# An expert up projection with W1 as the stationary operand, W1 fetched once per block, in an attention and mixture-of-experts layer

## The diff under test

- `up` turns round: a 128 x 128 piece of W1 is the stationary operand and the 128 columns of `xsT` move. The 4 matmuls of 512 columns become 16 of 128 (two pieces of the contraction for each of eight pieces of F), and the result has F on the partitions, as the down projection wants it. The 8 transpositions and both copies of `hbT` go.
- b1 is now a number per partition, so it goes into ACT's silu as its bias: 8 activations of 128 columns out of PSUM in place of DVE's two adds and ACT's two silus. DVE copies the block's eight bias columns (`b1_col`). All b1 and bs1 are fetched as 72 rows, transposed once by PE and copied by ACT (`bias_t`) in the second stage.
- W1 (1 MB) is fetched once per block, into one of four buffers, by ACT, three blocks ahead; the first three by SP in the second stage. SP fetches W2 alone with an expert.
- The rows `xs` have eight buffers in place of four, and their fetch waits for the add of block i - 5.
- The lists are written out for all 39 blocks, without a loop.

The attention's instructions are the same.

```diff
@@ -60,6 +60,9 @@
+        NF = F // P
+        bias_t = sb("bias_t", [P, NE + 1, NF], F32)
+        b1_all, bs1c = bias_t[:, 0:NE, :], bias_t[:, NE, :]
...
         out_f = out.rearrange("b s c -> (b s) c")
         out_v = out.rearrange("b (t p) c -> p (b t) c", p=P)
         qo.close()
 
-        we1 = sb("we1", [P, 2, KC, F], F32)
+        U = 4
+        w1b = sb("w1b", [P, U, KC, F], F32)
         we2 = sb("we2", [P, 2, NF, C], F32)
         r = ExitStack()
         zT_hi = sb("zT_hi", [P, KC, TILES * P], F32R, r)
...
-        bs1c = sb("bs1c", [P, NF], F32, r)
+        brows = w1b[0:(NE + 1) * NF, U - 1, 0, 0:P]
         bs2_bc = sb("bs2_bc", [P, C], F32, r)
...
-        b1_bc, b2_bc = stage[:, 0, :].rearrange("p (s n) -> p s n", s=2), stage[:, 1, :].rearrange("p (e n) -> p e n", e=NE)
-        s.update({n: sem(n) for n in ("b2in", "we_in")})
+        b2_bc = stage[:, 1, :].rearrange("p (e n) -> p e n", e=NE)
+        s.update({n: sem(n) for n in ("b1in", "b1_t", "b1_ready", "b2in", "we_in", "ebready")})
+        w1_in = [sem(f"w1_in{i}") for i in range(U)]
 
         def load_expert(sp, e):
-            sp.dma_start(we1[:, e % 2, :, :], w1[e].rearrange("(k p) n -> p k n", p=P)).then_inc(s["we_in"], 16)
             sp.dma_start(we2[:, e % 2, :, :], w2[e].rearrange("(k p) n -> p k n", p=P)).then_inc(s["we_in"], 16)
 
-        def load_b1(sp, e):
-            sp.dma_start(b1_bc[:, e % 2, :], b1[e:e + 1, :].broadcast_to([P, F])).then_inc(s["we_in"], 16)
+        def load_w1(eng, i, u):
+
+            e = eng.value_load(ebi[0:1, 0, bass.ds(i, 1)], min_val=0, max_val=NE - 1)
+            eng.dma_start(w1b[:, u, :, :], w1[bass.ds(e, 1), :, :].rearrange("a (k p) n -> p (a k) n", p=P)).then_inc(w1_in[u], 16)
         zbanks = [bank_q, bank_k, bank_m, bank_o]
 
         with nc.Block() as block:
...
-                    load_b1(sp, e)
                 sp.dma_start(b2_bc[:, :, :], b2.rearrange("(a e) c -> a e c", a=1).broadcast_to([P, NE, C])).then_inc(s["b2in"], 16)
-                sp.wait_ge(s["we_in"], 48 * 2)
+                sp.wait_ge(s["we_in"], 16 * 2)
                 sp.wait_ge(s["b2in"], 16)
+                sp.wait_ge(s["ebready"], 1)
+                for i in range(3):
+                    load_w1(sp, i, i)
                 with sp.Fori(0, G) as g:
 
                     sp.wait_ge(s["ysum"], 1 + 2 * g + 2)
...
-                act.dma_start(bs1c[:, :], bs1.rearrange("(a p) -> p a", p=P), allow_slow_non_contiguous=True).then_inc(s["bsin"], 16)
+                act.dma_start(brows[0:NE * NF, :], b1.rearrange("e (f p) -> (e f) p", p=P)).then_inc(s["b1in"], 16)
+                act.dma_start(brows[NE * NF:, :], bs1.rearrange("(a p) -> a p", p=P)).then_inc(s["b1in"], 16)
                 act.dma_start(bs2_bc[:, :], bs2.rearrange("(a n) -> a n", a=1).broadcast_to([P, C])).then_inc(s["bsin"], 16)
...
                 nc.scalar.activation(rt["p"][:, :, :], rt["d"][:, :, :], ACT.Exp).then_inc(s["rexp"], 1)
-                act.wait_ge(s["bsin"], 32)
+                act.wait_ge(s["b1_t"], 1)
+                nc.scalar.activation(bias_t[:, :, :], bank_t[1][:, 0:(NE + 1) * NF], ACT.Copy).then_inc(s["b1_ready"], 1)
+                act.wait_ge(s["b1_ready"], 1)
                 def shared(g):
...
+                pe.wait_ge(s["b1in"], 32)
+                nc.tensor.transpose(bank_t[1][:, 0:(NE + 1) * NF], brows, ident[0:(NE + 1) * NF, 0:(NE + 1) * NF]).then_inc(s["b1_t"], 1)
 
                 def prefix():
+                    pe.wait_ge(s["b1_ready"], 1)
...
-        U = 4
-
         e_ = ExitStack()
-        xs = sb("xs", [P, U, ROW], F32, e_)
+        XU = 8
+        xs = sb("xs", [P, XU, ROW], F32, e_)
         xsT = sb("xsT", [P, 2, KC, P], F32, e_)
-        hb = sb("hb", [P, 2, F], F32, e_)
-        hbT = sb("hbT", [P, NF, P], F32, e_)
+        hbT = sb("hbT", [P, 2, NF, P], F32, e_)
+        b1_col = sb("b1_col", [P, 2, NF], F32, e_)
...
-        LOOP = (NBLK - 3) // U
-        def steps(eng, step):
-
-            with eng.Fori(0, LOOP) as j:
-                for u in range(U):
-                    step(U * j + u, u, U, j)
-            for i in range(U * LOOP, NBLK):
+        s.update({n: sem(n) for n in "we_ready xsT_p xsT_c g1 b1_c hsilu g2 yadd yw_s added nopped".split()})
+        xs_in = [sem(f"xs_in{i}") for i in range(XU)]
+        bank_h, bank_x, bank_y = bank_s, bank_q, bank_m
+
+        def steps(step):
+            for i in range(NBLK):
                 step(i, i % U, NBLK - 1 - i, i // U)
 
...
                     load_expert(sp, e)
-                    load_b1(sp, e)
-                    sp.wait_ge(s["we_in"], 48 * (e + 1))
+                    sp.wait_ge(s["we_in"], 16 * (e + 1))
...
-                def load(i, u):
-                    act.dma_start(xs[:, u, :], slots[bass.ds(i * P, P), :]).then_inc(xs_in[u], 16)
+                def load(i):
+                    if i >= XU:
+                        act.wait_ge(s["added"], 16 * (i - XU + 2))
+                    act.dma_start(xs[:, i % XU, :], slots[i * P:(i + 1) * P, :]).then_inc(xs_in[i % XU], 16)
 
                 def silu(i, u):
+                    act.wait_ge(s["b1_c"], i + 1)
                     for h in range(2):
-                        act.wait_ge(s["hbias"], 2 * i + h + 1)
-                        hv = hb[:, u % 2, h * 512:(h + 1) * 512]
-                        nc.scalar.activation(hv, hv, ACT.Silu).then_inc(s["hsilu"], 1)
+                        act.wait_ge(s["g1"], 2 * i + h + 1)
+                        for c in range(NF // 2):
+                            f = h * NF // 2 + c
+                            last = nc.scalar.activation(hbT[:, u % 2, f, :], bank_h[h][:, c * P:(c + 1) * P], ACT.Silu,
+                                                        bias=b1_col[:, u % 2, f:f + 1])
+                        last.then_inc(s["hsilu"], 1)
 
                 def rows_t(i, u):
                     act.wait_ge(s["xsT_p"], i + 1)
                     nc.scalar.activation(xsT[:, u % 2, :, :], bank_x[:, 0:KC * P], ACT.Copy).then_inc(s["xsT_c"], 1)
 
                 def step(i, u, left, turn):
-                    act.wait_ge(s["hT_p"], 2 * i + 1)
-                    nc.scalar.activation(hbT[:, 0:NF // 2, :], bank_hT[0][:, :], ACT.Copy).then_inc(s["hTc_act"], 1)
                     if left >= 1:
                         silu(i + 1, u + 1)
                     if left >= 2:
                         rows_t(i + 2, u + 2)
                     if left >= 3:
 
-                        act.wait_ge(s["added"], 16 * (i + 1))
-                        load(i + 3, (u + 3) % U)
+                        load(i + 3)
+                        load_w1(act, i + 3, (u + 3) % U)
                 for i in range(3):
-                    load(i, i)
+                    load(i)
                 rows_t(0, 0)
                 silu(0, 0)
                 rows_t(1, 1)
-                steps(act, step)
+                steps(step)
 
...
                 def bias(i, u):
-                    slot = dve.value_load(ebi[0:1, 1, bass.ds(i, 1)], min_val=0, max_val=1)
-                    for h in range(2):
-                        dve.wait_ge(s["g1"], 2 * i + h + 1)
-                        nc.vector.tensor_tensor(hb[:, u % 2, h * 512:(h + 1) * 512], bank_h[h][:, :],
-                                                b1_bc[:, bass.ds(slot, 1), h * 512:(h + 1) * 512].rearrange("p a n -> p (a n)"),
-                                                ALU.add).then_inc(s["hbias"], 1)
+                    e = dve.value_load(ebi[0:1, 0, bass.ds(i, 1)], min_val=0, max_val=NE - 1)
+                    nc.vector.tensor_copy(b1_col[:, u % 2, :], b1_all[:, bass.ds(e, 1), :].rearrange("p a f -> p (a f)")).then_inc(s["b1_c"], 1)
 
                 def step(i, u, left, turn):
-                    dve.wait_ge(s["hT_p"], 2 * i + 2)
-                    nc.vector.tensor_copy(hbT[:, NF // 2:, :].rearrange("p f q -> p (f q)"), bank_hT[1][:, :]).then_inc(s["hTc_dve"], 1)
-                    if left >= 1:
-                        bias(i + 1, u + 1)
...
                     dve.wait_ge(s["added"], 16 * (i + 1))
                     dve.wait_ge(s["yadd"], 1 + i + 1)
-                    nc.vector.tensor_scalar(yw[:, u % 2, :], yb[:, u % 2, :], xs[:, u, bass.ds(e + (C + 1), 1)], None,
+                    nc.vector.tensor_scalar(yw[:, u % 2, :], yb[:, u % 2, :], xs[:, i % XU, bass.ds(e + (C + 1), 1)], None,
                                             ALU.mult).then_inc(s["yw_s"], 1)
+                    if left >= 2:
+
+                        dve.wait_ge(s["hsilu"], 2 * (i + 1))
+                        bias(i + 2, u + 2)
                 bias(0, 0)
-                steps(dve, step)
+                bias(1, 1)
+                steps(step)
...
+                def rows_t(i):
+
+                    pe.wait_ge(xs_in[i % XU], 16 * (i // XU + 1))
                     pe.wait_ge(s["xsT_c"], i)
-                def up(i, u):
+                def up(i, u, at):
```

(52 more changed lines are left out.)

19 lines of the change are left out of this document (6 added, 13 removed).

## What the kernel has to compute

```python
x = x + xattn(layernorm(x), ctx, ctx, mask, ...)     # x: 8 x 256 tokens of 256 numbers, 16 heads of 64
x = x + ffn(layernorm(x), ...)
# ffn, for the T = 2048 tokens z of 256 numbers; E = 8 experts, F = 1024, TOP_K = 2
probs = softmax(z @ Wg)
vals, idx = top_k(probs, 2)
weights = vals / (sum(vals) + 1e-9)
hpre = einsum('th,ehf->tef', z, W1) + b1
y = einsum('tef,efh->teh', silu(hpre), W2) + b2
out = einsum('te,teh->th', cw, y)                    # cw: the two weights of a token, 0 elsewhere
out = out + 0.1 * (silu(z @ Ws1 + bs1) @ Ws2 + bs2)
```

## The kernel as it stood

| | |
|---|---|
| median of 3 runs (lowest to highest) | 789.79 us (786.34 to 791.42) |
| the profiled execution, its own time | 789.91 us |
| its span in the profile | 788.2 us |
| PE busy | 710.8 us, 90% of the span |
| mean granted TensorE clock | 0.956 of full speed |
| the last stage, from the first transposition to the end | 455.65 to 788.2 us |

### One profiled run, no edit

One profiled execution on the slowest core, in us unless ns is written; L12 is line 12 of the kernel. 1 busy time (PEld: TensorE's weight loads), 2 busy tenths in 40 slices (PEclk: granted clock), 3 DMA queues, 4 the chain that ended last, 5 costly groups with the idle time before them and its releaser, 6 DMA issues. The chain is left out here.

```text
span 788.2 us, 12864 instructions
## 1 busy us (share of the span) xinstructions
PE 710.8 (90%) x4032; PEld 542.7 (69%) x4033; DVE 336.8 (43%) x686; ACT 285.9 (36%) x834; POOL 213.3 (27%) x231
## 2 busy tenths in 40 slices
PE   2789999999999975998889679999999999999995
PEld 2566786686788755978779637676766666667673
DVE  4357548728845642267232113333333332333331
ACT  3277536626744630351453112222222222222220
POOL 2064215214322321436740001212122121221212
PEclk9999999999999987579999979999999999999998
DMA  7300100370000003812320001525254334521210
GB/s 206 97 4 1 43 1 1 111 203 1 1 1 2 1 1 94 285 56 73 107 96 27 27 22 35 157 40 154 41 157 117 81 88 111 156 34 34 29 28 2
DMA packets 44786, 53.65 MB, mean 68 GB/s; under 512 B 9964, under 2 KB 39468, under 8 KB 44620
## 3 DMA queue, kind: packets, MB, share of 16 engines
q1 hardware_dynamic: 27324, 39.03, 15.2%
q0 software_dynamic: 7232, 8.68, 6.4%
q10 hardware_dynamic: 10192, 5.45, 2.9%
HBM read 37.22 MB, written 16.84 MB: 69 GB/s over the span
## 5 line engine op out<-in xcount | busy, mean ns | idle before, releaser
L1068 PE MATMUL bank_s<-we,xsT 128*128 x312 | 143.4, 603 | 2.5 <-issue 1.3
L1091 PE MATMUL bank_m<-we,hbT 128*128 x624 | 141.8, 380 | 3.2 <-issue 2.0
L1091 PEld LDWEIGHTS bank_m<-we,hbT 128*128 128x128 f32 x624 | 115.6, 190 | 19.4 <-issue 5.3
L202 POOL TENSOR_TENSOR stage<-stage,rsum 128x480 f32<-128x480 f32 x64 | 63.6, 995 | 188.9 <-DVE rsum L375 188.9
L271 ACT ACTIVATE stage<-bank_s,nmax 128x120 f32<-128x120 f32 x256 | 88.2, 370 | 47.3 <-DVE nmax L371 47.3
L1068 PEld LDWEIGHTS bank_s<-we,xsT 128*128 128x128 f32 x312 | 57.3, 194 | 60.7 <-issue 60.7
L994 ACT ACTIVATE hb<-hb 128x512 f32<-128x512 f32 x78 | 49.2, 630 | 130.2 <-DVE hb L1025 130.2
L1025 DVE TENSOR_TENSOR hb<-bank_s,stage 128x512 f32<-128x512 f32 x78 | 53.9, 691 | 82.8 <-PE bank_s L1068 82.5
L976 POOL TENSOR_TENSOR nop<-nop 128x1 f32<-128x1 f32 x39 | 7.3, 188 | 243.3 <-DVE yw L1041 243.3
L1036 DVE TENSOR_TENSOR yb<-bank_m,stage 128x256 f32<-128x256 f32 x39 | 16.6, 425 | 122.2 <-PE bank_m L1091 122.2
L977 POOL DMA_INDIRECT out_dram<-yw,xs x39 | 60.8, 1559 | 17.4 <-issue 16.5
(11 more groups left out here) (208 smaller groups left out, 1357.5 us busy)
## 6 DMA issues: line engine op xcount, KB each, us to landing
we<-in_L_ffn_W SPq DMA_DIRECT2D x16, 1024.0 KB, 7.5
slots<-stage SPq DMA_DIRECT2D x1, 5167.5 KB, 23.0
xs<-slots ACTq DMA_DIRECT2D x39, 132.5 KB, 2.1
stage<-in_L_ffn_b SPq DMA_DIRECT2D x8, 512.0 KB, 8.7
xg<-in_x SPq DMA_DIRECT2D x4, 512.0 KB, 4.2
stage<-in_L_ffn_Ws SPq DMA_DIRECT2D x2, 1024.0 KB, 6.9
out_dram<-xall SPq DMA_DIRECT2D x4, 512.0 KB, 3.0
stage<-in_L_xattn_Wv SPq DMA_DIRECT2D x1, 1024.0 KB, 9.4
```

The costliest lines, as they stand in the source:

```text
L202: nc.gpsimd.tensor_tensor(pt, pt, rsum[:, n % 2, h, :].rearrange("p (t a) -> p t a", a=1).broadcast_to([P, GT, SK]), ALU.mult).then_inc(s[ ...
L1068: last = nc.tensor.matmul(bank_h[h][:, :], xsT[:, u % 2, k, :], we1[:, bass.ds(slot, 1), k, h * 512:(h + 1) * 512].rearrange("p a n -> p ( ...
L1091: last = nc.tensor.matmul(bank_y[:, 0:C], hbT[:, f, :], we2[:, bass.ds(slot, 1), f, :].rearrange("p a c -> p (a c)"), start=f == 0, stop=f ...
```

## Expected

The prediction took PE's instruction list in the last stage as the bound. It removed 40.0 us and added 6.0, a net 34.0 us off 789.9, giving 755.9 us, with a range of 748 to 774.

## On the chip

Faster: a run takes 4.7% less time than it did.

The changed kernel takes 751.83 us in the median (750.61 to 752.56, 4 runs), the kernel before 789.06 us beside it (786.34 to 791.42, 4 runs): a ratio of 0.953, 95% interval 0.949 to 0.956. The forecast was 755.9 us, the range 748 to 774. The profiled execution took 752.56 us, its span is 750.8 us.

The account below looks back on a forecast made before the run.

Parts of the forecast that it names:

- The bound: Last stage: PE is busy 16.00 of 16.00 us at full clock, so its list is the path.
- The up projection: Each block's up: 32 pairs of weight load and matmul at 0.112 us, 3.58 us, 0.15 more than before.
- The first rival: Up projection: weight loads do not hide behind 128 columns; up takes 7.0 us, the kernel 887 us; chance 0.05.
- The block: Last stage: a new block takes 3.58 + 0.22 + 3.46 = 7.25 us.
- the rows' waits: Mid-stage: PE's six waits on the rows' fetch, 3.8 us, all go with eight buffers.
- the end: Stage's end: the last down projection follows directly, so the 2.13 us after the last transpositions go; 2.1 us saved.
- second rival: Mid-stage: the adds become the path if landings take over 5.85 us in every block; kernel about 828 us; chance 0.04.
- third rival: Ahead of the down projection: part of PE's ebi loads shows; 767 us at 0.3 per block, about 805 at 1.34; chance 0.10.
- The start: Stage's start, first up to second: 32 pairs at half the clock take 7.0 us; 1.5 us saved in all.
- what follows it: Stage's start, after the first up: ACT's second half of silu and the copy take 2.0 us.
- what went ahead of it: Stage's start: the first up no longer has two ebi loads ahead of it, counted as 0.4 us.
- The stage's beginning: Second stage: one transposition and one copy more add 0.3 us.

Follow-up runs that it names:

- a6_transposes: The changed kernel with eight f32 transpositions of hbT put back on PE ahead of each block's up projection, without the copies: 785.04 us.
- a2_no_refetch: The changed kernel without the fetches of W1 after the first four blocks, reading those four blocks' weights on and on: 751.69 us.
- b1_eight_rows: The kernel before with only the last stage's lists written out and eight row buffers, a fetch waiting for the add of eight blocks before: 784.32 us, ratio 0.9952.
- a1_four_buffers: The changed kernel with four row buffers in place of eight, a rows' fetch waiting for the add of four blocks before: 761.08 us.
- a5_more_loads: The changed kernel with two further loads from ebi on PE ahead of the down projection, four in place of two: 800.07 us, ratio 1.015.
- a9_both: The changed kernel with unread transpositions filling PE's idle time before the last stage, and a second PSUM bank for the down projection: 747.90 us, ratio 0.949.

## Afterwards

### Why the prediction was right

**The bound.** "PE's list is the path, and any edit there counts as it stands" is shown: 0.88 us put back into each block cost 33.2 us (a6_transposes), and 35 fetches of W1 left out gave nothing back (a2_no_refetch).

**The up projection.** 0.112 per pair was forecast from three rows; it is 0.1116, for 32 pairs (the "16 pairs" in the prediction's last list is a slip). The run with 64 columns shows that the floor is 0.110 whatever the columns, and that 128 columns fit beside it. The first rival is out. By the rule of the Trainium skill that the prediction weighed (page "TensorE: Matmul & The Clock Gate", section "Part 3: Packing small matmuls — row/col tiling"), `up` would have taken 7.0 us. It takes 3.57 with all 128 rows in every load, so the measurement decides against that rule for loads like these.

**The block.** 7.25 us forecast, 7.245 found. From the second `up` to the last down projection I had 37 x 0.88 + 3.8 + 2.1 - 38 x 0.15, or 32.8 us, and 32.6 went. That this is so close is in part luck: the rows' waits gave 0.5 more than I had, and the end 1.0 less (below).

**The rows' waits.** The term of 3.8 us (4.3 from `up` to `up`) is right, and could be had alone (b1_eight_rows). What the prediction didn't see is that the same buffers are worth nine microseconds in the changed kernel (a1_four_buffers): W1's fetch now stands behind the rows' fetch on ACT's queue, and the loads from `ebi` behind the rows' wait in PE's list. Written with four buffers the change would have ended at 761 us, still inside the range.

**The adds** (second rival). The bound of 5.85 us per landing wasn't reached in the median: 3.8, with a longest of 6.0, and 4.6 with half as much again. W1 left earlier than I had put it, 5.0 us into the block (569.45) and not about 7. ACT's issues didn't wait for its activations: the rows' fetch left at 568.42, while the silus ran (568.20 to 569.34), and W1's during the copy of the rows (569.21 to 569.61).

**The loads from `ebi`** (third rival). I took 0, and it is 0. The argument, that 14 pairs of `up` cover 1.6 us, was close to its edge: about 0.3 us were to spare, and a second pair of loads shows with 1.29 us on average (a5_more_loads).

**The mis-sized terms.** 4.1 us lie between 755.9 and 751.8; 3.4 of them are in the spans (37.4 less, not 34.0), the rest is the profiled execution's distance from the median. The start is the largest: 1.5 us forecast, 4.0 found from the first rows' transposition to the second `up`. I let the whole first `up` run at half the clock, 7.0 us; the full clock came back at about 459.1, 3 us into it, and it took 5.08. The earlier trace rows held a hint of this: 6.41 us is less than twice 3.43, since the clock came back at about 463.3 there, ahead of that `up`'s end. In the nine profiled runs that have this `up` and this start it took 5.07 to 5.21, so this isn't chance. Smaller parts are what follows it (1.7 us, not 2.0) and what went ahead of it (0.6, not 0.4). The end: I wrote that the last down projection "follows directly", and overlooked that it writes the bank that DVE is still reading, which costs 1.0 us from start to start (4.49 in place of 3.46); a second bank gives 0.9 of it back (a9_both). The stage's beginning: 0.3 us later was forecast for the second stage, and it came 0.7 earlier. That is no gain of the change: from the gate's first matmul to the first rows' transposition it is 135.28 us before and 135.22 now (320.37 to 455.65, 319.70 to 454.92), so the second stage cost nothing and the shift lies ahead of it. With the same program ahead of it the stage began anywhere between 452.35 and 455.53 us in the profiled runs here.

### What to carry to other kernels

When PE's list is the path, count its instructions by their start-to-start distance and ignore what goes off the other engines, save at the stage's ends, where nothing covers it: 37 blocks times 0.88 us was the result. A wait that shows no idle time can still cost, if the engine's sequencer has something slow behind it, such as a load of a number; put those loads ahead of the wait. And before you count a buffer's worth by the idle time that it removes, look at what stands behind the waiting fetch on its queue, since one late transfer moves the next into the one after it.
